# Attention over key blocks with token tiles prepared in between: order of normalising, row maximum and statistics

### What is the reference?

```python
x = x + _layernorm(attn(_layernorm(x), Wq, Wk, Wv, Wfc, bfc, gamma, beta))
x = x + _layernorm(ffn(_layernorm(x), base_W, base_b, ..., router_W, router_b))

def attn(x, ...):                       # x: 4 x 8192 x 1024, float32
    q, k, v = x @ Wq, x @ Wk, x @ Wv
    scores = where(causal, q @ k.T / 32, -inf)
    out = layer_norm(softmax(scores) @ v + v, gamma, beta)
    return out @ Wfc + bfc

def ffn(x, ...):                        # 6 experts of rank 16, top 2, beside a dense layer
    base = x @ base_W.T + base_b
    shared = (x @ shared_A.T) @ shared_B.T
    routed = sum_e gate_e * (x @ routed_A[e].T) @ routed_B[e].T
    return base + shared + routed
```

### Which lines change?

On TensorE a tile's transposes all move behind the values of the iteration. On VectorE the first tile of an iteration is normalised, then the row maximum is taken, then the statistics of the next tile; a second tile (group 0 alone) follows. On ScalarE the root of the next tile moves behind the exponentials, and the PSUM bank of the copy follows the new order.

```diff
@@ tensor_prog
                 for u in range(u0, u1):
                     scores(u)
-                    ks = pre_tiles(g, u - u0)
-                    for k in ks[:1]:
-                        pre(k)
                     if u - 1 >= u0:
                         probs(u - 1)
                     if u - 2 >= u0:
                         values(u - 2)
-                    for k in ks[1:]:
+                    for k in pre_tiles(g, u - u0):
                         pre(k)
@@ scalar_prog
                 for u in range(u0, u1):
-                    ks = pre_tiles(g, u - u0)
-                    for k in ks:
-                        x_rstd(k + 1)
-                    b = nt
-                    nt += len(ks[:1])
                     if u - 1 >= u0:
                         pt_copy(u - 1)
                     exps(u)
                     ring_loads(s=u, av=u - 3 if u - 3 >= u0 else u0 - 1)
-                    for k in ks[:1]:
-                        x_copy(k, b % 2)
-                    for k in ks[1:]:
+                    ks = pre_tiles(g, u - u0)
+                    for k in ks:
+                        x_rstd(k + 1)
                         x_copy(k, nt % 2)
                         nt += 1
                     done["x"] += len(ks)
@@ vector_prog
                 for u in range(u0, u1):
                     if u - 3 >= u0:
                         gather(u - 3)
-                    for k in pre_tiles(g, u - u0):
-                        x_stats(k + 1)
+                    ks = pre_tiles(g, u - u0)
+                    for k in ks[:1]:
                         x_hat(k)
                     rowmax(u)
+                    for k in ks[:1]:
+                        x_stats(k + 1)
+                    for k in ks[1:]:
+                        x_hat(k)
+                        x_stats(k + 1)
```

### Where does the old version spend its time?

The page is one execution under the profiler, slowest core; times in us unless marked ns, Lnnn a source line. Parts: engine busy times, 40 slices in busy tenths (PEclk is TensorE's granted clock), DMA queues, the critical chain, the costliest instruction groups (busy, mean ns, idle before and its releaser), DMA issues.

```text
span 1938.1 us, 26196 instructions; the slowest of 8 cores (1924.4 to 1938.1 us)
## 1 busy us (share of the span) xinstructions
PE 1631.0 (84%) x8994; PEld 812.2 (42%) x9136; DVE 932.8 (48%) x1639; ACT 736.1 (38%) x1321; POOL 69.4 (4%) x127
## 2 busy tenths in 40 slices
PE   1756976977997899789997899978999979999974
PEld 1323443443443444444443444443444444444432
DVE  3243445655564546454464444554444554333463
ACT  2123443443434433443334333353333353333342
POOL 3000001001000000010000000001000001000000
PEclk9978998998999999999999999999999999999996
DMA  9994246255541754156432646325454324423101
GB/s 194 199 263 117 71 147 221 84 187 198 196 158 67 235 198 162 56 200 229 148 142 76 216 165 214 113 82 199 159 176 169 119 71 169 174 111 150 44 22 44
DMA packets 57059, 288.07 MB, mean 149 GB/s; under 512 B 7376, under 2 KB 7520, under 8 KB 46688
## 3 DMA queue, kind: packets, MB, share of 16 engines
q10 hardware_dynamic: 11232, 163.58, 23.1%
q1 hardware_dynamic: 26784, 69.22, 11.4%
q0 software_dynamic: 18912, 53.58, 10.5%
HBM read 245.02 MB, written 52.43 MB: 153 GB/s over the span
## 4 chain that ended last, share of the span: by engine, by line
PE 60%; DVE 13%; DMA 7%; ACT 7%; issue 6%; DVEq 5%; ACTq 1%; POOL 0%; SPq 0%; POOLq 0%
PE psC L374 23%; PE psB L354 9%; PE psA L354 7%; PE psT L291 5%; DVEq L756 5%; PE psB L303 4%; PE psA L303 4%; PE psC L303 3%; DVE s_bns L754 3%; DMA s_wkT<-wkT 3%; DVE s_acc L842 2%; ACT s_fb L535 2%; DVE s_xhat L776 2%; DMA vscr<-s_xhat 2%; PE psA L335 2%
## 5 line engine op out<-in xcount | busy, mean ns | idle before, releaser
L374 PE MATMUL psC<-s_ring,s_PT 128*128 128x512 bf16 x2017 | 471.5, 382 | 12.3 <-DVE s_acc L809 5.8
L543 ACT ACTIVATE s_PT<-psT 128x1024 bf16<-128x1024 bf16 (+2 forms) x144 | 137.2, 952 | 438.0 <-PE psT L291 438.0
L374 PEld LDWEIGHTS psC<-s_ring,s_PT 128*128 128x128 bf16 x2112 | 202.1, 99 | 229.3 <-issue 15.4
L809 DVE SCALAR_TENSOR_TENSOR s_acc<-s_acc,s_al,psC 128x1024 f32<-128x1024 f32 x112 | 143.4, 1280 | 285.7 <-PE psC L374 285.7
L354 PE MATMUL psA<-s_ring,s_qT 128*128 128x512 bf16 x1088 | 248.2, 381 | 1.3 <-ACT s_qT L609 1.3
L354 PE MATMUL psB<-s_ring,s_qT 128*128 128x512 bf16 (+1 forms) x1088 | 246.2, 381 | 0.0
L521 ACT ACTIVATE s_lns<-s_lns,s_cst 128x1 f32<-128x1 f32 x192 | 56.3, 293 | 474.7 <-DVE s_lns L758 238.7
L291 PE MATMUL psT<-s_ident,s_xhat 128*128 128x128 bf16 x512 | 46.5, 244 | 147.7 <-DVE s_xhat L776 126.4
L354 PEld LDWEIGHTS psB<-s_ring,s_qT 128*128 128x128 bf16 x1088 | 110.2, 102 | 125.6 <-issue 14.9
L354 PEld LDWEIGHTS psA<-s_ring,s_qT 128*128 128x128 bf16 x1088 | 106.5, 98 | 129.0 <-issue 3.4
L789 DVE TENSOR_REDUCE s_nmx<-psB 128x1 f32<-128x1024 f32 x56 | 68.5, 1223 | 81.2 <-PE psB L354 81.2
(11 more groups left out here) (144 smaller groups left out, 1913.2 us busy)
## 6 DMA issues: line engine op xcount, KB each, us to landing
s_ring<-vscr ACTq DMA_DIRECT2D x36, 2048.0 KB, 9.7
s_ring<-kscr ACTq DMA_DIRECT2D x35, 2048.0 KB, 8.6
s_xs<-xkv SPq DMA_DIRECT2D x64, 512.0 KB, 5.4
vscr<-s_xhat SPq DMA_DIRECT2D x64, 256.0 KB, 6.0
s_xres<-xkv POOLq DMA_DIRECT2D x32, 512.0 KB, 9.0
out<-s_fb POOLq DMA_DIRECT2D x32, 512.0 KB, 3.0
s_ring<-mscr ACTq DMA_DIRECT2D x7, 2048.0 KB, 9.5
kscr<-s_xT SPq DMA_DIRECT2D x56, 256.0 KB, 7.0
```

What stands on the lines that cost most here:

```text
L374: mm = pe.matmul(out=ps[2][:, h * 512:(h + 1) * 512], lhsT=PT[u % 2][:, k * 128:(k + 1) * 128], rhs=v[:, k * D + h * 512:k * D + (h + 1) * ...
L543: act.activation(out=dst, in_=psT[nt % 2][:, 0:n], func=AF.Copy).then_inc(done, 1)
L809: v.scalar_tensor_tensor(out=a, in0=a, scalar=f, in1=ps[2][:], op0=ALU.mult, op1=ALU.add).then_inc(v_acc, 1)
```

### How fast was the old version?

| what | value |
|---|---|
| median of 3 runs | 1948.8 us |
| the profiled execution's own time | 1939.68 us |
| its span, slowest core (all: 1924.4 to 1938.1) | 1938.1 us |
| TensorE matmuls busy | 1631.0 us (84%), x8994 |
| VectorE busy | 932.8 us (48%), x1639 |
| ScalarE busy | 736.1 us (38%), x1321 |
| mean granted TensorE clock, all cores | 0.950 to 0.953 |
| token tiles' transposes (L291, s_xhat): busy; idle before for VectorE | 46.5 us; 126.4 us |

### What happened to the run time?

New time over old: 0.9675, so faster.

The changed kernel takes 1883.8 us (median of four runs) against 1947.9 us for the kernel before on the same chip: ratio 0.9675, 95% interval 0.9653 to 0.9696, 3.3% faster. In one of the four, at 2114 us, the cores of one die were granted a clock of 0.81; such runs, of either kernel, are left out of this and all later ratios.

What follows compares the result with a forecast made beforehand. TensorE was taken to bound the attention iterations; of 74 us of waits for the tile, 41 would go, plus 6 x 1.6 = 10 off the first waits, about 50 us, giving 1899 us, range 1882 to 1926.

Steps and rivals of the forecast that it cites:

- first group: Group 0, where transfers and ScalarE hold the token tiles: counted as no gain or loss either way.
- ordinary waits: TensorE's stops behind the scores for the normalised tile, outside groups' first iterations: all gone, 41 of 74 us saved.
- The first iterations: First iteration of each of six groups: tile still waits for the output addition; only 1.6 us off each, 10 us.
- the faster scores behind the shorter first waits: Matmuls behind the long first waits, transposes at half clock: shorter waits may spare a few us, not counted.
- What was to come back: Short masked iterations with VectorE still at statistics when value sums need draining, and later last key-tile stores: a few us lost.
- The way to slower: ScalarE's tile copy (1.02 us) at iteration's end delays next probability copy, 45 tiles: about 1990 us; chance of slower 0.04.

### Why was the prediction right?

The prediction was 1899 us in a range of 1882 to 1926, faster by over 2% with a chance of 0.66; measured were 1883.8 us, ratio 0.9675 (0.9653 to 0.9696). The side and the mechanism were right, the size was short by about a quarter: some 50 us forecast, 64 measured between the medians. The measured time lies only 2 us inside the lower end of the range.

**The main cause.** TensorE stopped behind the scores in nearly every iteration that prepares a token tile, since VectorE took the next tile's statistics (1.6 us) ahead of writing this one. The change lets those stops vanish: the waits for the tile after the first group fell from 74.0 to 28.1 us, which is 45.9 of the 56.7 us between the two profiled executions. That these waits carry the gain is shown by taking each half of the change alone: with only TensorE's order changed the kernel took 1897.1 us, with only VectorE's and ScalarE's 1886.8 us, with both 1883.8. Either half took the ordinary waits away (26.8 and 24.9 us of waits left over groups 2 to 6, against 56.9 before and 18.8 with both). The halves are two ways to the same end, so their savings don't add up. With the orders of before and the statistics taken twice the kernel took 2074.7 us, each wait longer by about the statistics' length (1.55 us against 1.59), and the clock lower behind some of them; the same double statistics in the new order cost 11.4 us. And with no order changed but the statistics left out, the stretch of groups 2 to 6 gained 36.0 of the 45.0 us that the change gains there, though the whole kernel gained less than forecast (ratio 0.9829), in good part since two cores ran part of group 1 at a clock of 0.81.

**The ordinary waits, forecast at 41 us.** They fell from 40.9 to 5.6 us, so 35.3. Only half of the 40.9 us were waits of the kind that the forecast priced (32 of them, 0.6 us each); the other 20.5 us were seven waits of 1.4 to 6.2 us early in the groups, behind masked scores that take TensorE 1.0 to 1.9 us in place of 3.6. The one that is left, in group 1, ends when an earlier tile's store lands; VectorE stood idle 7.30 us for it. It was 6.2 us before, 6.2 with VectorE's and ScalarE's order alone and 3.1 with TensorE's order alone; what makes that store late is not shown.

**The first iterations, forecast at 10 us.** The six waits fell from 33.1 to 22.5 us, 10.6, because only the statistics could leave the way there; the tile still waits for the output addition of the group before. Preparing that tile one iteration later exchanged the wait of 3.9 us for one of 3.25 us for the first probabilities.

**What was left out of the sum.** Groups 1 to 6 gained 54.9 us, of which the waits are 45.9. The other 9 were not in the sum. About 6 are the 0.16 us by which each stop is longer than its row says (38 stops gone). Another 1.4 are the faster scores behind the shorter first waits, which the prediction named and did not count (28.2 us for the six score matrices there before, 26.7 after). Some 1.5 us are not assigned. The clock is no rival for the whole: in groups 2 to 6 the time at its lower level fell from 71.7 to 64.9 us, worth 3.4 us at most. The first group, forecast at nothing either way, gained 1.7. Together that is 56.6 of the 56.7 us between the two profiled spans; the 7 us up to the medians' 64 are spread among repetitions of the kernel before, whose profiled execution was one of its faster ones (1939.7 against 1944.9 to 1948.8 us), and no row shows them.

**What was to come back.** A few us were set against the gain for VectorE being late with the value sums in short iterations, and for late stores. Neither showed: TensorE's waits for the drained sums are 5.8 us before and 5.4 after, and after the first group TensorE waits for no transfer of keys or values. The room is small, though; with 1.6 us more of statistics it was used up in group 1, with a wait of 2.54 us.

**The way to slower.** It was that ScalarE's later copy of the tile would hold up the next probability copy. The ScalarE trace has the copy done 1.2 us after the tile's transposes and starts the next probabilities' copy only 2.8 us later, when TensorE has transposed them. TensorE no longer waits for a copy of a tile at all; of the 22.5 us of such waits before, 21.3 lay in the first group, where other waits took their place.

### What carries over to other kernels?

On an engine that runs in order, put what the bottleneck waits for ahead of what only the next round needs; it pays even when that engine is half idle, as VectorE was at 48%. Then check whether moving the consumer later does the same: here either half alone gave 34 or 38 of the 45 us that both gave in groups 2 to 6, so one would nearly do, and a sum that counts both would be too high. Price a stop of TensorE by the distance between starts, not by its idle row, and look at the granted clock behind it: when the waits of groups 2 to 6 grew by 63 to 66 us, the lower clock behind them cost some 30 us more. Do this on several cores, since one pair can have a low clock of its own.

### What did the runs show of the hardware?

TensorE's granted clock fell to the lower of its two levels (1.2 GHz in place of 2.4) behind some stops of 2.1 to 2.3 us that came every 25 to 27 us, with full work between: 1.00 ahead of the stop and 0.50 in the 3.3 us behind it, in the kernel with the old order and the statistics doubled. Over groups 2 to 6 of its core 7 the mean clock was 0.94, against 0.97 before, where the ordinary stops are 0.66 us. Behind a first wait of 5.2 us the next 5 us ran at the lower level throughout; behind one of 3.6 us part of them did. The window of before:

```profile
1067.00:1072.00 5.00, 4.23 (x17) 2.07 (x18) 1.75 (x2) 2.48 (x5) 2.73 (x5) 0.50 0.92 288
```

The window of after:

```profile
1027.00:1032.00 5.00, 4.55 (x27) 2.87 (x28) 2.84 (x5) 2.66 (x5) 3.77 (x7) 0.69 0.53 132
```

17 matmuls against 27 are listed in the same 5 us. The Trainium skill, page "TensorE: Matmul & The Clock Gate", section "HAM oscillation — how this bites in real kernels", tells of waits for data between bursts that leave each next burst at half rate, and its section "A second HAM failure mode: psum-queue depth-cycling" of short idle times that do so as well; the traces agree with both, with 0.50 behind the long wait of 5.2 us and 0.50 behind a stop of 2.3 us.

A clock of 0.81 also struck pairs of cores, for a reason that no run here shows. It is no mixture of the two levels: each 10 us read by itself has 0.81, and 16 score matmuls take 4.38 us in place of 3.62, stops or not. With the statistics doubled in the old order cores 0 and 1 had it for some 160 us, while cores 2 and 3 of the same die stood at 0.96 and 0.97 over those 160 us. With the statistics left out cores 4 and 5 had it in group 1, with mean clocks over the kernel of 0.942 and 0.943 beside others at 0.953 to 0.958. With a metric of the slowest core, some 10 us of gain can vanish so (1902.4 us against 1893.6 for the slowest of the six others).
